# Gated cross-attention with a mixture of experts: inputs centred by a turning matrix of minus one, third queries behind the second exponential, GpSimd's power ahead of its last low parts

## The chip, the cores and the metric

The kernel runs on all 8 cores of one Trainium2 chip, one batch row of the input on each core. There is no exchange between the cores. The time is that of the slowest core, in microseconds; a profile is taken of one execution. TensorE is called PE in the rows, VectorE DVE, ScalarE ACT, GpSimd POOL and SyncE SP.

## What is computed

For each of 8 rows x (128 x 256) and its context y (128 x 256):

```
x = x + tanh(g_xattn) * attention(layernorm(x), y)     # 16 heads of 8 channels; keys = values = y
x = x + tanh(g_ffn)   * ffn(layernorm(x))
attention: weight = softmax(q^T k / sqrt(8)), a = weight v, per head, over 256 positions
ffn:  scores = softmax(h gate_weight^T), 8 experts in 4 groups; the 2 best groups, in them the 2 best experts
      routed = sum over experts of w * down(silu(gate h) * up h), width 176 each
      shared = down(silu(gate h) * up h), width 352
```

## The kernel before

**Precision.** Products that must be exact in float32 are made from float32r halves: each operand is split into a high part (rounded to float32r) and a low part (the rest), and three products are summed: high by high, high by low, low by high. Weights are split on the chip. For the gate and up weights (`wgu`, five blocks `BLOCKS`, a gate half and an up half each) GpSimd makes both parts (`high` L306, `low` L311), but ScalarE makes the high parts of the last block (L393). The down weights' high parts come from ScalarE (L396), their low parts from GpSimd in four pieces (L334). Other products on TensorE are plain float32, and each such matmul leaves two records in the trace.

**Attention.** Heads go in 8 pairs. For pair p, `scores(p)` (L628) multiplies queries and keys into one of two PSUM tiles; VectorE takes the maximum of each row (L455) and writes it, in a high and a low part, beside the queries (L461, L463). `shift(p)` (L636, L641) puts the queries, with the maxima transposed in, into the one bank `shifted`; it holds fillers (`busy`, L602) between its two steps for p below 4. ScalarE copies it (`shifted_queries`, L373, semaphore `m_done`). `less_maxima(p)` (L663) multiplies again, transposed, into the one tile `STP`, now with the maxima taken off, interleaved with the scores of pair p + 3; ScalarE makes the exponentials of it (`exponentials(p)`, L377), the last pair's in two halves. `values(g, c)` (L685) multiplies with the values, four heads at a time. The result of group g is copied to SBUF (`attention_copy`, L369 on ScalarE, L451 on VectorE for group 2) and turned by TensorE (`turn(g)`, L694). VectorE divides by the sum (L474, L476) into `aT`, features along the partitions of one half (`TC` = 2): 96 of 128 rows from the first three groups (k = 0), 32 from the last (k = 1).

**Residual and second layernorm.** The mean over the 256 columns is taken off by a matmul: `centre(k, v, first)` (L729) multiplies by I - 1/L and by -1/L, four products for each part k. It is done for the transposed input `xTsb`, which comes by a DMA of its own, and again for `aT`, both summed in `centred[k]`. VectorE copies that bank to `cT_hi` (L482) and subtracts for `cT_lo` (L486). In a bank of its own TensorE sums x (identity times `xtok`, L752) and the turned attention (L759); from it VectorE computes statistics (L496 to L500, `fve` is variance + eps) and copies x1 (L501). GpSimd raises `fve` to the power -1/2 (`frs`, L325) and makes three small values from it (L327, L328, L330). The layernorm's scale is applied behind the gate and up matmuls, through `frs`, `fhalf`, `shw` and `fsq`.

**Feed-forward.** `gate_up(j)` (L777) runs block j's gate half and up half, 6 matmuls each; within `gate_up(2)` stands `act_turn(0)` (L794). The router works on 8 columns beside block 0's gate: L505, L508, the exponential L402, then small VectorE steps. The tanh of block 0 (L407) needs `fhalf`, the product L564 needs `shw`. `act_turn(j)` transposes, `down(j)` (L808) multiplies by the down weights, waiting for the pieces of `wd_lo`. L596 adds x1, and SyncE writes the output.

**Order.** All of it is written by hand: every engine has one list of instructions, held together by semaphores, and an engine carries out its list in order. The lists of TensorE (from L700 on), ScalarE (L367 to L386), VectorE (L446 to L501), GpSimd (L313 to L335) and SyncE (L269 to L275) are all touched by the change. GpSimd's list before: power and small values stand behind the last low parts of block 4.

Of the kernel before, what the change touches and what calls it, by code (L numbers as in the profile page):

```python
# [22 lines left out]
TC = L // 128  # L23
# [23 lines left out]
C_ID, C_L4, C_L8, C_CENTRE = 0, 128, 144, 208  # L47
C_ALL = C_CENTRE + 128
# [37 lines left out]
def flamingo_kernel(nc, x, y, xT, yT, gates_in_dram, wgu_dram, wd_dram, consts, out):  # L86
    with ExitStack() as ctx:
# [15 lines left out]
        centre_own, centre_other = cst[:, C_CENTRE:C_CENTRE + 128], sb("centre_other", [128, 128])  # L103
# [24 lines left out]
        xTsb = sb("xTsb", [128, TC, W])  # L128
# [31 lines left out]
        with ExitStack() as attention:  # L160
# [13 lines left out]
        x_in, y_in, const_in, v_in, gates_in, xT_in = (  # L174
            sem(n) for n in ("x_in", "y_in", "const_in", "v_in", "gates_in", "xT_in"))
# [18 lines left out]
        st_mm, exp_done, av_mm, av_sb, av_t = (  # L194
            sem(n) for n in ("st_mm", "exp_done", "av_mm", "av_sb", "av_t"))
        a_rec, a_norm, c_mm, x1_mm, x1_sb = (
            sem(n) for n in ("a_rec", "a_norm", "c_mm", "x1_mm", "x1_sb"))
# [81 lines left out]

        @block.gpsimd  # L280
        def _(pool):
# [30 lines left out]

            for j in range(NB):  # L313
# [10 lines left out]
            pool.wait_ge(f_ve, 1)  # L324
            pool.tensor_tensor(frs[:, :], fve[:, :], mhalf[:, :], ALU.pow).then_inc(f_rstd, 1)  # L325
            pool.wait_ge(f_rstd, 1)
            pool.tensor_scalar(fhalf[:, :], frs[:, :], 0.5, 1.0, ALU.mult, ALU.mult).then_inc(f_half, 1)  # L327
            pool.tensor_tensor(fsq[:, :], frs[:, :], frs[:, :], ALU.mult).then_inc(f_sq, 1)  # L328
            pool.wait_ge(f_sq, 1)
            pool.tensor_scalar(shw[:, :], fsq[:, :], 0.5, 1.0, ALU.mult, ALU.mult).then_inc(f_sh, 1)  # L330
# [7 lines left out]
        def _(act):  # L338
# [87 lines left out]
        def _(dve):  # L426
            dve.memset(idle[:, :].bitcast(F32), 0.0).then_inc(idle_set, 1)  # L427
            dve.memset(mxs[:, :, :, :].bitcast(F32), 0.0).then_inc(dve_set, 1)
            dve.memset(centre_other[:, :], -1.0 / L).then_inc(dve_set, 1)
# [19 lines left out]
            def attention_copy(g):  # L449
                dve.wait_ge(av_mm, g + 1)  # L450
                dve.tensor_copy(avsb[:, g, :], av_bank(g)).then_inc(av_sb, 1)  # L451
# [49 lines left out]
            dve.tensor_copy(x1[:, :], x1_bank).then_inc(x1_sb, 1)  # L501
# [97 lines left out]
        def _(pe):  # L599
# [45 lines left out]
            def less_maxima(p):  # L645

                ahead = p + 3 if p else PAIRS
# [42 lines left out]
            def turn(g):  # L690
                pe.wait_ge(av_sb, g + 1)
# [30 lines left out]
            scores(3)  # L722
            shift(2)

            def centre(k, v, first):
                tokens = tokens_of[k]
                for c in range(TC):
                    for n in range(TC):
                        mm = pe.matmul(centred[k][:, c, :], centre_own if n == c else centre_other[:, :], v[:, n, tokens],  # L729
                                       start=(first and c == n == 0), stop=(not first and c == n == TC - 1))  # L730
                return mm

            for p in range(1, PAIRS):
                less_maxima(p)
                if p >= 2:
                    values((p - 2) // TC, p % TC)
                if p + 2 < PAIRS:
                    shift(p + 2)
                if p == PAIRS - 2:
                    turn(0)  # L740
                    pe.wait_ge(dve_set, 2)
                    pe.wait_ge(xT_in, 16)
                    pe.wait_ge(const_in, 16)
# [7 lines left out]
            pe.wait_ge(x_in, 16)  # L751
# [137 lines left out]
```

## Time and profile before

| | us |
|---|---|
| median of 3 runs | 54.68 (54.46 to 54.7) |
| the profiled execution, own time | 54.83 |
| its span, slowest core (7) | 52.7 |
| spans of all cores | 51.2 to 52.7 |

| engine | busy us | share of the span |
|---|---|---|
| PE | 47.1 | 89% |
| POOL | 36.3 | 69% |
| DVE | 30.7 | 58% |
| ACT | 26.9 | 51% |

The chain of work that ended last, on core 7, by engine: POOL 46%, PE 21%, DMA 16%, DVE 6%. PE's busy share counts fillers too. The 2.1 us between a span and its own time lie ahead of the first and behind the last instruction. Times in the rows are counted from the start of a core's span, and the cores' spans don't start their work at the same point: what matters is each core's own order.

### The profile page before, as it was taken

How to read it: one execution, taken by the hardware profiler on the slowest of the kernel's cores; microseconds unless marked ns; L12 is line 12 of the kernel's file. 1: busy time of each engine (PE TensorE's matmuls, PEld its weight loads, DVE VectorE, ACT ScalarE, POOL GpSimd, SP SyncE). 2: the span in 40 equal slices, each digit the busy share in tenths (PEclk: the TensorE clock that was granted, in tenths of full speed). 3: DMA queues.
4: the chain of work that ended last, by engine and by line, in shares of the span. 5: the costliest groups of instructions: out<-in, count | busy, mean ns of one | idle time of the engine just before them, and what ended most of it. 6: DMA issues, size and time to landing. Idle time of an engine off the chain costs nothing.

```text
span 52.7 us, 1054 instructions; the slowest of 8 cores (51.2 to 52.7 us)
## 1 busy us (share of the span) xinstructions
PE 47.1 (89%) x387; PEld 38.8 (74%) x387; DVE 30.7 (58%) x89; ACT 26.9 (51%) x50; POOL 36.3 (69%) x42
## 2 busy tenths in 40 slices
PE   1999999998999998989999999999939999999900
PEld 1999767876985554548438999988639999999800
DVE  3307636999988999200133356503999997991330
ACT  0737468058197899795527999006406316323000
POOL 5509300069999999999999999998999999000000
PEclk9999999999999999999999999999999999999999
DMA  0580599999999999730000000000000000000002
GB/s 0 92 231 20 157 369 336 306 332 339 319 353 336 381 316 359 300 152 0 12 0 0 0 0 0 0 0 0 0 0 0 0 0 12 0 0 0 6 1 99
DMA packets 1877, 6.36 MB, mean 121 GB/s; under 512 B 336, under 2 KB 1104, under 8 KB 1744
## 3 DMA queue, kind: packets, MB, share of 16 engines
q1 hardware_dynamic: 1584, 6.16, 35.2%
q10 hardware_dynamic: 288, 0.13, 1.0%
q8 instruction: 3, 0.05, 0.4%
q14 instruction: 2, 0.02, 0.1%
HBM read 6.16 MB, written 0.13 MB: 119 GB/s over the span
## 4 chain that ended last, share of the span: by engine, by line
POOL 46%; PE 21%; DMA 16%; DVE 6%; SPq 3%; issue 2%; ACT 1%; POOLq 0%; ACTq 0%
POOL wgu_lo L311 32%; DMA wgu<-wgu_dram 16%; POOL wgu_hi L306 12%; PE MR L808 10%; PE S L777 5%; PE STP L777 2%; PE STP L794 2%; PE AV L794 1%; POOL frs L325 1%; DVE act_ L564 1%; DVE yo L596 1%; POOL vt L322 1%; ACT e L402 1%; SPq L272 1%; SPq L271 1%
## 5 line engine op out<-in xcount | busy, mean ns | idle before, releaser
L311 POOL TENSOR_TENSOR wgu_lo<-wgu,wgu_hi 128x512 fp32r<-128x512 f32 (+4 forms) x10 | 16.9, 1696 | 0.7
L455 DVE TENSOR_REDUCE S<-S 128x4 f32<-128x1024 f32 x8 | 9.8, 1230 | 1.1 <-PE S L628 0.9
L306 POOL TENSOR_SCALAR wgu_hi<-wgu 128x960 fp32r<-128x960 f32 (+4 forms) x8 | 6.6, 823 | 4.8 <-DMA wgu<-wgu_dram 4.8
L377 ACT ACTIVATE probs<-STP 128x1024 f32<-128x1024 f32 (+1 forms) x9 | 8.3, 931 | 2.5 <-PE STP L663 2.3
L334 POOL TENSOR_TENSOR wd_lo<-wd,wd_hi 128x1024 fp32r<-128x1024 f32 (+1 forms) x4 | 8.3, 2111 | 0.0
L602 PE MATMUL S<-idle 128*128 128x256 f32 x27 | 5.9, 388 | 1.2 <-DVE idle L427 1.2
L602 PEld LDWEIGHTS S<-idle 128*128 128x128 f32 x27 | 5.2, 287 | 1.4 <-DVE idle L427 1.2
L373 ACT ACTIVATE qm<-MR 64x256 fp32r<-64x256 f32 x8 | 3.0, 378 | 3.3 <-PE MR L641 3.2
L663 PE MATMUL STP<-qm,ks 32*128 32x256 f32 x32 | 4.0, 324 | 0.6 <-ACT probs L377 0.4
L628 PE MATMUL S<-ks,qs 32*128 32x256 f32 x32 | 4.0, 327 | 0.0
L602 PE MATMUL AV<-idle 128*128 128x256 f32 x26 | 4.0, 285 | 0.0
L777 PE MATMUL S<-wgu_hi,cT_hi 128*128 128x256 f32 (+3 forms) x16 | 3.9, 328 | 0.0
L685 PE MATMUL AV<-probs,vt 128*32 128x256 f32 x48 | 3.8, 391 | 0.0
L777 PE MATMUL S<-wgu_lo,cT_hi 128*128 128x256 f32 (+3 forms) x16 | 3.8, 318 | 0.0
L777 PE MATMUL S<-wgu_hi,cT_lo 128*128 128x256 f32 (+3 forms) x16 | 3.8, 317 | 0.0
L663 PEld LDWEIGHTS STP<-qm,ks 32*128 32x128 f32 x32 | 2.5, 183 | 1.5 <-issue 1.0
L602 PEld LDWEIGHTS AV<-idle 128*128 128x128 f32 x26 | 3.4, 189 | 0.1
L396 ACT ACTIVATE wd_hi<-wd 128x1024 fp32r<-128x1024 f32 (+1 forms) x4 | 3.5, 939 | 0.0
L636 PEld LDWEIGHTS MR<-qs,identr 128*128 128x128 f32 x8 | 1.5, 186 | 2.5 <-issue 1.2
L636 PE MATMUL MR<-qs,identr 128*128 128x256 f32 x8 | 3.1, 387 | 0.2
L451 DVE COPY avsb<-AV 128x256 f32<-128x256 f32 x1 | 0.4, 425 | 4.6 <-PE AV L685 4.6
L413 ACT ACTIVATE hT_hi<-STP 128x384 fp32r<-128x384 f32 (+1 forms) x3 | 1.6, 528 | 3.0 <-PE STP L794 3.0
(151 smaller groups left out, 103.3 us busy)
## 6 DMA issues: line engine op xcount, KB each, us to landing
wd<-wd_dram SPq DMA_DIRECT2D x1, 1792.0 KB, 17.3
wgu<-wgu_dram SPq DMA_DIRECT2D x2, 512.0 KB, 13.2
wgu<-wgu_dram SPq DMA_DIRECT2D x1, 960.0 KB, 10.3
wgu<-wgu_dram SPq DMA_DIRECT2D x1, 832.0 KB, 12.3
wgu<-wgu_dram SPq DMA_DIRECT2D x1, 712.0 KB, 8.3
cst<-consts_dram SPq DMA_DIRECT2D x1, 168.0 KB, 4.6
xn<-x_dram SPq DMA_DIRECT2D x1, 144.5 KB, 3.1
yn<-y_dram ACTq DMA_DIRECT2D x1, 128.0 KB, 3.4
```

What stands on the lines that cost most here:

```text
L306: pool.tensor_scalar(wgu_hi[:, c], wgu[:, c], 1.0, 1.0, ALU.mult, ALU.mult).then_inc(w_high[j], 1)
L311: pool.tensor_tensor(wgu_lo[:, c], wgu[:, c], wgu_hi[:, c].bitcast(F32), ALU.subtract).then_inc(w_low[j], 1)
L334: pool.tensor_tensor(wd_lo[:, c, :], wd[:, c, :], wd_hi[:, c, :].bitcast(F32), ALU.subtract).then_inc(wd_low, 1)
L377: act.activation(probs[:, 2 * p:2 * p + 2, c, :], STP[:, :, c, :], ACT.Exp).then_inc(exp_done, 1)
L455: dve.tensor_reduce(maxima_of(p), S[p % 2][:, :, :].rearrange("p h (c s) -> p (h c) s", s=L), AX.X, ALU.max, negate=True).then_inc(s_max, 1)
L602: pe.matmul(bank, idle[:, 0:128], idle[:, :], start=True, stop=True)
L628: return pe.matmul(S[p % 2][:, n, L * c:L * c + L], qs[r, g, 128 * c:128 * c + 128], ks[r, g, :], start=True, stop=True)
L636: pe.matmul(shifted, identr[:, :], qs[:, p // 2, :], start=True, stop=False)
L663: mm = pe.matmul(ST[n][:, c, :], ks[r, p // 2, 128 * c:128 * c + 128], qm[r, p // 2, :], start=True, stop=True)
L685: mm = pe.matmul(av_bank(g)[32 * i:32 * i + 32, :], vt[:, c, h, :], probs[:, h, c, :], start=(c == 0), stop=(c == TC - 1))
L777: mm = pe.matmul((up_bank if up else gate_bank)(j)[:, 0:width], tokens[:, c, :], w[:, c, :], start=(n == c == 0), stop=(n == 2 and c == TC ...
L808: mm = pe.matmul(y_bank, tokens[0:K, c, :], weights[0:K, c, :], start=(n == c == 0), stop=(n == 2 and c == NC - 1))
```

## The change

- **Input centring.** `centre` and the transposed input go, with its DMA. `centred_input(k)` multiplies `xc` (mean - x, already there for the queries) by -I: this turns it and gives (x - mean) transposed, two matmuls for each part. `less_attention(k)` subtracts the mean of the attention part, with a matrix of -1/L and both halves as moving data, two matmuls. The attention part itself is added by VectorE: `high_part` adds `aT` on the way to `cT_hi`, a new `whole_part` writes the sum back to PSUM, `low_part` subtracts from it. VectorE's order is now both high, both whole, both low parts.
- **Residual.** x is no longer multiplied by the identity; the residual bank holds only the turned attention, and its two transposes run within `gate_up(0)`, ahead of the wait for the low parts. VectorE adds x and writes x1 before the statistics.
- **Attention order.** `less_maxima(1)` (now without interleaved scores) and `scores(4)` come before `shift(2)`, and `shift(2)` and `shift(3)` follow each other. On ScalarE the second exponential comes before the copy of queries 2.
- **End of attention on PE.** `turn(1)` comes right behind `turn(0)`; both last `values` come before `turn(2)`; the fillers go.
- **GpSimd.** The power and its three small values come before the low parts of block 4.
- **SyncE.** The values' DMA is issued behind block 0 of the weights.

```diff
@@ sync
-            sp.dma_start(vtok[:, :, :], yT).then_inc(v_in, 16)
-            sp.dma_start(xTsb[:, :, :], xT).then_inc(xT_in, 16)
             for j in range(NB):
                 sp.dma_start(wgu[:, block_columns(j)], wgu_dram[:, block_columns(j)]).then_inc(w_in[j], 16)
+                if j == 0:
+                    sp.dma_start(vtok[:, :, :], yT).then_inc(v_in, 16)
@@ gpsimd
+            def row_scale():
+                pool.wait_ge(f_ve, 1)
+                pool.tensor_tensor(frs[:, :], fve[:, :], mhalf[:, :], ALU.pow).then_inc(f_rstd, 1)
...
             for j in range(NB):
                 pool.wait_ge(w_in[j], 16)
                 for up in range(2):
+                    if j == NB - 1 and not up:
+                        row_scale()
                     if j < HIGH_ON_POOL:
                         high(j, up)
                     low(j, up)
@@ scalar
-            shifted_queries(0)
-            exponentials(0)
-            shifted_queries(1)
-            for p in range(1, PAIRS - 1):
+            for p in range(2):
+                shifted_queries(p)
+                exponentials(p)
+            shifted_queries(2)
+            for p in range(2, PAIRS - 1):
                 shifted_queries(p + 1)
                 exponentials(p)
@@ vector
             def high_part(k):
                 dve.wait_ge(c_mm, k + 1)
-                dve.tensor_copy(cT_hi[:, :, tokens_of[k]], centred[k]).then_inc(c_high, 1)
+                dve.tensor_tensor(cT_hi[:, :, tokens_of[k]], aT[:, :, tokens_of[k]], centred[k], ALU.add).then_inc(c_high, 1)
+
+            def whole_part(k):
+                dve.tensor_tensor(centred[k], aT[:, :, tokens_of[k]], centred[k], ALU.add).then_inc(c_whole, 1)
 
             def low_part(k):
-                dve.wait_ge(c_high, k + 1)
+                dve.wait_ge(c_whole, k + 1)
...
             for k in range(2):
                 high_part(k)
+            dve.wait_ge(c_high, 2)
+            for k in range(2):
+                whole_part(k)
+            for k in range(2):
                 low_part(k)
 
             dve.wait_ge(x1_mm, 1)
-            dve.bn_stats(fst[:, :], x1_bank).then_inc(f_bn, 1)
+            dve.wait_ge(x_in, 16)
+            dve.tensor_tensor(x1[:, :], x1_bank, xtok, ALU.add).then_inc(x1_sb, 1)
+            dve.wait_ge(x1_sb, 1)
+            dve.bn_stats(fst[:, :], x1[:, :]).then_inc(f_bn, 1)
...
-            dve.tensor_copy(x1[:, :], x1_bank).then_inc(x1_sb, 1)
@@ tensor
             less_maxima(0)
             shift(1)
             scores(3)
+            less_maxima(1)
+            scores(4)
             shift(2)
-            def centre(k, v, first):
...
-            for p in range(1, PAIRS):
-                less_maxima(p)
-                if p >= 2:
-                    values((p - 2) // TC, p % TC)
+            shift(3)
+
+            def centred_input(k):
+                for c in range(TC):
+                    pe.matmul(centred[k][:, c, :], xc[:, 128 * c:128 * c + 128], negated[:, tokens_of[k]],
+                              start=(c == 0), stop=False)
+
+            def less_attention(k):
+                pe.wait_ge(a_norm, k + 1)
+                for c in range(TC):
+                    v = aT[:, c, tokens_of[k]]
+                    mm = pe.matmul(centred[k], less_mean[:, :], v.unsqueeze(1).to_broadcast([128, TC, v.shape[-1]]),
+                                   start=False, stop=(c == TC - 1))
+                mm.then_inc(c_mm, 1)
+
+            def residual():
+                for c in range(TC):
+                    mm = pe.transpose(x1_bank[:, 128 * c:128 * c + 128], aT[:, c, :], ident)
+                mm.then_inc(x1_mm, 1)
+
+            for p in range(2, PAIRS):
+                less_maxima(p, p + 3)
+                values((p - 2) // TC, p % TC)
                 if p + 2 < PAIRS:
                     shift(p + 2)
                 if p == PAIRS - 2:
                     turn(0)
-                    centre(0, xTsb, True)
-            turn(1)
-
+                    turn(1)
             values(GROUPS - 1, 0)
+            values(GROUPS - 1, 1)
             turn(2).then_inc(av_t, 1)
-            values(GROUPS - 1, 1)
-            centre(1, xTsb, True)
-            pe.matmul(x1_bank, ident, xtok, start=True, stop=False)
+            centred_input(1)
             turn(GROUPS - 1).then_inc(av_t, 1)
-            for k in range(2):
-                pe.wait_ge(a_norm, k + 1)
-                centre(k, aT, False).then_inc(c_mm, 1)
-                busy(2, ST[1][:, 0, :])
-            for c in range(TC):
-                mm = pe.matmul(x1_bank[:, 128 * c:128 * c + 128], aT[:, c, :], ident, start=False, stop=(c == TC - 1))
-            mm.then_inc(x1_mm, 1)
+            centred_input(0)
+            less_attention(0)
+            less_attention(1)
...
                         if n == 2 and j == 0 and up == 0:
+                            residual()
                             pe.wait_ge(c_low, 2)
```

## Rows read from the trace of the kernel before

**Rows 1.** Spans of the cores: us from first to last instruction, granted clock.

```profile
core 1: 52.4 us, clock 1.000
```

**Rows 2.** Timeline, core 7: start, us, engine, line, operation, tiles, [idle before it, releaser].

```profile
31.47 3.79 POOL L311 TENSOR_TENSOR wgu_lo<-wgu,wgu_hi 128x512 fp32r<-128x512 f32 x3
...
35.20 0.57 POOL L325 TENSOR_TENSOR frs<-fve,mhalf 128x1 f32<-128x1 f32 x1
...
39.09 0.44 PE L794 MATMUL AV<-cst,act_ 128*128 128x128 f32 x2 [0.97 <-DVE act_ L564]
```

**Rows 3.** Chain of work that ended last, core 1: start, us, what.

```profile
24.96 0.87 PE S L729 x8
...
28.71 1.01 PE AV L729 x8
29.72 0.51 PE STP L752 x2
...
33.16 4.57 PE S L777 x24
```

**Rows 4.** Timeline, core 7, shifts and less-maxima of pairs 1 to 3.

```profile
13.05 0.39 PE L636 MATMUL MR<-qs,identr 128*128 128x256 f32 x1
...
14.24 0.38 PE L663 MATMUL STP<-qm,ks 32*128 32x256 f32 x2
...
14.25 0.38 PE L628 MATMUL S<-ks,qs 32*128 32x256 f32 x2
...
14.35 0.38 ACT L373 ACTIVATE qm<-MR 64x256 fp32r<-64x256 f32 x1 [1.36 <-PE MR L641]
...
15.98 0.38 PE L663 MATMUL STP<-qm,ks 32*128 32x256 f32 x2
```

**Rows 5.** Timeline, core 7, the last pairs and the last group's way out.

```profile
22.79 0.50 PE L663 MATMUL STP<-qm,ks 32*128 32x256 f32 x4 [0.15 <-ACT probs L377]
...
23.34 1.03 ACT L377 ACTIVATE probs<-STP 128x1024 f32<-128x1024 f32 x1
...
25.02 0.50 PE L663 MATMUL STP<-qm,ks 32*128 32x256 f32 x4
...
25.56 1.08 ACT L377 ACTIVATE probs<-STP 128x512 f32<-128x512 f32 x2 [1.19 <-PE STP L663]
...
27.33 0.64 PE L685 MATMUL MR<-probs,vt 128*32 128x256 f32 x8
...
28.03 0.38 ACT L369 ACTIVATE avsb<-MR 128x256 f32<-128x256 f32 x1 [1.39 <-PE MR L685]
...
29.33 0.38 PE L694 MATMUL S<-cst,avsb 128*128 128x128 f32 x2
```

**Rows 6.** Timeline, core 7, high part, gates and statistics.

```profile
30.61 0.36 DVE L482 CAST cT_hi<-S 128x192 fp32r<-128x192 f32 x1 [0.40 <-PE S L729]
...
32.45 0.43 DVE L496 BATCH_NORM_STATS2 fst<-STP 128x6 f32<-128x256 f32 x1 [0.28 <-PE STP L759]
...
32.91 0.49 PE L777 MATMUL S<-wgu_hi,cT_lo 128*128 128x360 f32 x2
...
33.13 0.15 DVE L500 TENSOR_SCALAR fve<-fmv 128x1 f32<-128x1 f32 x1
```

**Rows 7.** Core 1: the line of fve (ns min/median/max, first and last start), then timeline.

```profile
L500 DVE TENSOR_SCALAR fve<-fmv x1: 154/154/154, 33.9 to 33.9; 128x1 f32<-128x1 f32 x1
...
34.92 0.57 POOL L325 TENSOR_TENSOR frs<-fve,mhalf 128x1 f32<-128x1 f32 x1
...
38.82 0.44 PE L794 MATMUL AV<-cst,act_ 128*128 128x128 f32 x2
```

**Rows 8.** Timeline, core 7: last three pieces of wd_lo, and the start of `down(3)`.

```profile
38.78 5.99 POOL L334 TENSOR_TENSOR wd_lo<-wd,wd_hi 128x768 fp32r<-128x768 f32 x3
...
47.83 0.48 PE L808 MATMUL MR<-wd_hi,hT_hi 128*128 128x256 f32 x2
```

**Rows 9.** Busy time by window, core 7: PE, PEld, DVE, ACT, POOL, granted clock, DMA.

```profile
37.00:39.00 2.00, 1.12 (x6) 0.76 (x5) 1.90 (x11) 0.50 (x1) 2.00 (x2) 1.00 0.00 0
```

More of the change, by code:

```diff
@@ L45 @@
 X_UNIT, X_ONES, X_ALL = L, L + ROW, L + ROW + 1
-C_ID, C_L4, C_L8, C_CENTRE = 0, 128, 144, 208
-C_ALL = C_CENTRE + 128
+C_ID, C_L4, C_L8, C_NEG = 0, 128, 144, 208
+C_ALL = C_NEG + 128
 def expert_segments(j):
@@ L83, with flamingo_kernel @@
 WD_PIECES = (slice(0, 4), slice(4, 7), slice(7, 10), slice(10, NC))
-def flamingo_kernel(nc, x, y, xT, yT, gates_in_dram, wgu_dram, wd_dram, consts, out):
+def flamingo_kernel(nc, x, y, yT, gates_in_dram, wgu_dram, wd_dram, consts, out):
     with ExitStack() as ctx:
@@ L102, in flamingo_kernel @@
         warm = sb("warm", [128, 1])
-        centre_own, centre_other = cst[:, C_CENTRE:C_CENTRE + 128], sb("centre_other", [128, 128])
+        negated = cst[:, C_NEG:C_NEG + 128]
+        less_mean = sb("less_mean", [128, 128])
         mhalf = sb("mhalf", [128, 1])
@@ L172, in flamingo_kernel @@
         MR = ps("MR", [128, 2, L])
-        x_in, y_in, const_in, v_in, gates_in, xT_in = (
-            sem(n) for n in ("x_in", "y_in", "const_in", "v_in", "gates_in", "xT_in"))
+        x_in, y_in, const_in, v_in, gates_in = (
+            sem(n) for n in ("x_in", "y_in", "const_in", "v_in", "gates_in"))
         w_in = [sem(f"w_in{j}") for j in range(NB)]
@@ L193, in flamingo_kernel @@
             sem(n) for n in ("s_mm", "s_max", "m_hi", "m_lo", "m_t", "m_done"))
[L194 to L197, printed above, removed]
+        st_mm, exp_done, av_mm, av_sb, third_sb, av_t = (
+            sem(n) for n in ("st_mm", "exp_done", "av_mm", "av_sb", "third_sb", "av_t"))
+        a_rec, a_norm, c_mm, c_whole, x1_mm, x1_sb = (
+            sem(n) for n in ("a_rec", "a_norm", "c_mm", "c_whole", "x1_mm", "x1_sb"))
         f_bn, f_mv, f_ve, f_rstd, f_half, f_sq, f_sh = (
@@ L311, in low @@
                 pool.tensor_tensor(wgu_lo[:, c], wgu[:, c], wgu_hi[:, c].bitcast(F32), ALU.subtract).then_inc(w_low[j], 1)
+            def row_scale():
+                pool.wait_ge(f_ve, 1)
+                pool.tensor_tensor(frs[:, :], fve[:, :], mhalf[:, :], ALU.pow).then_inc(f_rstd, 1)
+                pool.wait_ge(f_rstd, 1)
+                pool.tensor_scalar(fhalf[:, :], frs[:, :], 0.5, 1.0, ALU.mult, ALU.mult).then_inc(f_half, 1)
+                pool.tensor_tensor(fsq[:, :], frs[:, :], frs[:, :], ALU.mult).then_inc(f_sq, 1)
+                pool.wait_ge(f_sq, 1)
+                pool.tensor_scalar(shw[:, :], fsq[:, :], 0.5, 1.0, ALU.mult, ALU.mult).then_inc(f_sh, 1)
             for j in range(NB):
@@ L323, in _ @@
                                            tg[:, 0:1], 1.0, ALU.mult, ALU.mult).then_inc(vt_set, 1)
[L324 to L330, printed above, removed]
             pool.wait_ge(wd_in, 16)
@@ L450, in attention_copy @@
                 dve.wait_ge(av_mm, g + 1)
-                dve.tensor_copy(avsb[:, g, :], av_bank(g)).then_inc(av_sb, 1)
+                dve.tensor_copy(avsb[:, g, :], av_bank(g)).then_inc(third_sb, 1)
             def maxima(p):
@@ L643, in shift, with less_maxima @@
                 mm.then_inc(m_t, 1)
-            def less_maxima(p):
-                ahead = p + 3 if p else PAIRS
+            def less_maxima(p, ahead=PAIRS):
                 pe.wait_ge(m_done, p + 1)
@@ L690, in turn @@
             def turn(g):
-                pe.wait_ge(av_sb, g + 1)
+                if g == 2:
+                    pe.wait_ge(third_sb, 1)
+                else:
+                    pe.wait_ge(av_sb, min(g + 1, 3))
                 for c in range(TC):
@@ L722, in _ @@
             scores(3)
+            less_maxima(1)
+            scores(4)
             shift(2)
-            def centre(k, v, first):
-                tokens = tokens_of[k]
+            shift(3)
+            def centred_input(k):
                 for c in range(TC):
[L728 to L731, printed above, removed]
-            for p in range(1, PAIRS):
-                less_maxima(p)
-                if p >= 2:
-                    values((p - 2) // TC, p % TC)
+                    pe.matmul(centred[k][:, c, :], xc[:, 128 * c:128 * c + 128], negated[:, tokens_of[k]],
[14 more added lines that the diff above has]
+                values((p - 2) // TC, p % TC)
                 if p + 2 < PAIRS:
@@ L833, in constants @@
     c[:, C_L4:C_L4 + 16] = np.tril(np.ones((4, 4)), -1).reshape(1, 16)
-    c[:, C_CENTRE:C_CENTRE + 128] = np.eye(128) - 1.0 / L
+    c[:, C_NEG:C_NEG + 128] = -np.eye(128)
     c[:, C_L8:C_L8 + 64] = np.tril(np.ones((8, 8)), -1).reshape(1, 64)
```

11 lines of the change are left out of this document (4 added, 7 removed).

## The prediction

> **What bounds the kernel now.** I read the spans of the cores first, since the time is that of the slowest. Core 7 took 52.7 us, core 1 took 52.4, the others 51.2 to 52.1 [rows 1]. These two are late for different reasons, and both matter here.
>
> Core 7's chain of waits is GpSimd for 46% of the span. GpSimd turns out low parts of weights without a pause; the last three (second of block 3, both of block 4) run from 31.47 to 35.26, and only behind them stands the power that gives the row scale `frs`, at 35.20. The turn of block 0's activations (`act_turn(0)`) follows at 39.09, after TensorE had stood for 0.97 us [rows 2]. So from start of the power to turn is 3.89 us, and behind 39.09 TensorE runs on to the end.
>
> Core 1's chain is TensorE nearly all the way: the centring of the transposed input (8 records, 0.87 and 1.01 us), the identity product of x (0.51), then 24 gate and up matmuls without a hole [rows 3]. There the scale input `fve` was ready at 34.05 (33.9 + 0.15), the power started at 34.92, the turn at 38.82 [rows 7]. TensorE could have reached the turn about 0.1 earlier: from first gate matmul to turn is 5.80 us on cores 0, 4 and 6, where the scale is early, 5.91 on core 1 and 6.92 on core 7. An earlier power alone is therefore worth up to 1 us on core 7 and 0.1 on core 1. **What helps core 1 sets the new time**, and I cost the parts on core 7's rows, then carry the shifts to core 1.
>
> **Third queries behind the second exponential.** Before, TensorE runs `shift(2)` (13.05), then `less_maxima(1)` with `scores(4)` (14.24), `shift(3)`, `less_maxima(2)` (15.98) [rows 4]. The change lets `less_maxima(1)` go first, at 13.05, since it waits for the same copy of queries 1. The second exponential gains 1.2 us, but nothing waits for it alone. `shift(2)` and `shift(3)` now stand back to back, and they share one PSUM bank: `shift(3)` must wait until ScalarE has copied queries 2. A shift start to that copy's start is 1.30 (13.05 to 14.35), the copy 0.38, to the next shift 0.05; `shift(3)` to `less_maxima(2)` 1.20 [rows 4]. If `shift(2)` starts 0.66 after `less_maxima(1)`, `less_maxima(2)` comes at 13.05 + 0.66 + 1.73 + 1.20 = 16.64, which is 0.66 late; the bounds are 0.66 and 0.89. The 0.66 takes it that scores and less-maxima matmuls overlap as they do now in the interleaved form (start 14.24 and 14.25, next pair 0.22 later); 0.89 is two groups of 0.44 one after the other (the pitch of a group of four that stands alone). I take 0.66, the row's own form. The Trainium skill ("TensorE: Matmul & The Clock Gate", Part 3: Packing small matmuls) says that weight loads overlap running matmuls only if their row groups differ, and pairs 1 and 4 lie in different ones: by this rule 0.66, without it 0.89; the trace's 0.01 between the two kinds agrees.
> This delay isn't absorbed: from there each `less_maxima` waits for the exponential before (0.15 behind it) [rows 5], a loop of 1.72 us with no slack. Exponential 6 moves from 23.34 to 24.00. This part is a loss.
>
> **PE order around pair 7.** Centring of the input (0.87) stood between exponential 6, done at 24.37, and `less_maxima(7)` at 25.02. Now only `turn(0)` and `turn(1)` stand there, done before the exponential. So `less_maxima(7)` comes 0.14 behind 25.03, at 25.17, and the last exponential 0.54 later, at S = 25.71 where it was 25.56. Net of the loss: +0.15 (bounds +0.15 to +0.39).
>
> **From the last exponential to the gates**, by distances from S. Before: last values 1.77, ScalarE's copy of the last group 2.47 to 2.85, but `turn(3)` only at 3.77 to 4.15, behind centring (1.01) and identity product (0.51); high part 0 at 5.05, the gates' first low-activation matmul (32.91) 7.35 [rows 5, 6]. After:
> - `values(3,1)` no longer waits behind `turn(2)`: 1.20; the copy 1.90 to 2.28; `turn(2)` and two input matmuls fill that wait. `turn(3)` 2.50 to 2.88.
> - DVE: first 12 heads' reciprocal and product end at 2.96, last four at 3.45.
> - Input matmuls for part 0 until 3.20 (4 records of 0.11 to 0.13), then two products with the -1/L matrix, moving 2 x 96 columns: 4 records. The row for 256 columns is 0.26 a record (0.51 for two) and for 96 it is 0.11, so 192 columns lie between 0.11 and 0.26; I take 0.165, end 3.86, result 4.07. Part 1: 0.44 more, result 4.48.
> - High parts on DVE, 0.36 (192 columns) [rows 6] and 0.23: 4.10 to 4.75. The input added there, not copied, has no row; an addition from PSUM and SBUF (the low part, 0.36) is as long as the copy, so 0 more, at most 0.1. First gate matmul 4.85.
> - Now new: two whole parts and two low parts follow, 0.38, 0.25, 0.38, 0.23 by pitch, so lows are ready at 6.05, where TensorE, with 4 matmuls (0.74) and the two residual transposes (0.26), has come to 5.85: a stall of 0.28. Low matmuls at 6.13.
> Against 7.35 that is 1.22 earlier, less 0.08 for a fresh start of the pipeline, less the 0.15 of S: **1.0 us** (0.75 with the 0.89 bound).
>
> **The row scale.** x is now added on DVE before the statistics (0.42, the old copy of x1 that stood behind them), and this comes behind both lows: 6.08, statistics 6.52, and from there 0.83 to `fve` (32.45 to 33.28) [rows 6], so 7.35 from S, where it was 7.72. With S this is 0.2 earlier, in effect unchanged. The gain is the queue: GpSimd reaches the power once block 3 is done, at 32.74 or, if block 0's transfer lands earlier by its 0.93 earlier issue, 31.8. Both are ahead of `fve`, so the two DMAs taken from or moved on SyncE's queue cost and bring nothing here; the values' transfer is needed only once block 0's first low part is done, 2.6 us after its landing.
> Core 1: fve at 34.05 - 0.22 = 33.83, power 0.12 to 0.19 behind, turn at 33.98 + 3.89 = 37.87. By TensorE: 38.70 - 1.0 = 37.70. The later one decides: 38.82 - 37.87 = **0.95 us gained on core 1**, span 51.45. Core 7: 33.28 - 0.22 + 0.15 + 3.89 = 37.10 for 39.09, span 50.7. Core 1 stays behind.
>
> **GpSimd after the power.** Power to next work is 1.24 (35.20 to 36.44), two low parts 2.56, four pieces of `wd_lo` 8.33. They end 12.13 behind the power's start; `down(3)` needs the last at turn + 8.74 [rows 8] = power + 12.63. The cover is 0.5 us; the first piece, 6.19 behind the power, has 0.4 against `down(0)`, which starts 2.7 behind the turn.
>
> **Sum.** Slowest core 52.7 to 51.45: 54.83 - 1.25 = 53.58 us against the profiled execution's own 54.83; 0.15 less against the median 54.68: 53.4. I add 0.1 for five new semaphore steps of some 0.02 each: **53.5 us**, 2.2% faster.
>
> **The rivals.**
> 1. *The early phase costs more or the end gives less.* The loss is 0.89, not 0.66, the 192-column product costs 0.26 a record, additions 0.1 more: 0.23 + 0.38 + 0.2 = 0.8 of 1.2 gone, 54.3. For: two shifts in a row are a new pattern. Against: each length has a row. 0.17.
> 2. *It does nothing for the slowest core.* The slowest core is one that is late from its start (core 1), its DVE chain from last exponential to `fve` gets longer by the moved addition and the wait for lows, and this decides in place of TensorE: 54.5, no change. 0.10.
> 3. *GpSimd becomes the bound.* If its pieces run over the 0.4 to 0.5 us of cover, `down` waits; 0.3 over gives 53.8. It is inside the range; 0.08.
> 4. *Slower: TensorE's clock.* The fillers between the two centring steps go and stalls come near 15 us and ahead of the gates. If the granted clock fell to 1.2 GHz for half of the 24 matmuls' 4.57 us [rows 3], that costs 2.3 us: 55.8. It decides from 1.2 us of added matmul time on. Against it: with TensorE only 1.12 of 2.00 us busy around the 0.97 us gap the granted clock stayed 1.00, that is 2.4 GHz [rows 9]. 0.07.
> 5. *Better:* both starts come early on all cores, or the last stage packs as on core 7: 52.8. 0.08.
> The forecast has 0.50.
>
> **How the numbers follow.** The range reaches from rival 5 to just past rivals 1 and 2: 52.8 to 54.6. A measurement here tells apart about 0.5% (0.27 us). Faster by more than that (below 54.41): forecast, 1 in most of its spread, 3 and 5, together 0.80. Same: 2 and the rest of 1, 0.12. Slower: 4 and an overrun of 1, 0.08.
>
> **What would show it.** Right: second exponential about 1.2 us earlier against the start of scores, the third 0.66 later; S within 0.4; first gate matmul 4.8 to 5.0 behind S; a short stall ahead of the low-activation matmuls; the power 0.1 to 0.2 behind `fve` on every core; no gap above 0.3 ahead of `act_turn(0)`. Wrong: a loss above 0.9 in the early phase; DVE between c_mm and `fve` above 3.4 us; a granted clock below 1 in the gates; `down` waiting for `wd_lo`; core 1's kind no longer the slowest.

## The result, and the profile after

| | before | changed |
|---|---|---|
| median, us | 54.57 (54.38 to 54.70) | 53.17 (53.01 to 53.26) |
| ratio | | 0.9743 [0.9701, 0.9785] |
| profiled execution, own time | 54.83 | 53.26 |
| its span, slowest core | 52.7 (core 7) | 51.1 (core 6) |
| spans of all cores | 51.2 to 52.7 | 50.3 to 51.1 |

The chip has a second, slower state in some executions: the ratios, here and below, leave out the executions that were taken for it, while the times in us are medians over all.

The change saves 1.4 us, 2.6%, where 2.2% was forecast. The page of the changed kernel, busy times and share of the chain by engine:

```profile
PE 45.3 (89%) x363; PEld 37.1 (73%) x363; DVE 30.9 (61%) x91; ACT 26.9 (53%) x50; POOL 36.3 (71%) x42
PE 68%; ACT 13%; DVE 9%; issue 3%; POOL 1%; ACTq 0%; POOLq 0%
```

GpSimd is as busy as before (36.3 us), but its share of the chain fell from 46% to 1%: the same work stands elsewhere in its list. The timeline of core 6, the slowest, at the places of rows 4:

```profile
13.86 0.38 PE L677 MATMUL STP<-qm,ks 32*128 32x256 f32 x2
13.97 0.39 PE L643 MATMUL S<-ks,qs 32*128 32x256 f32 x2
...
14.40 0.38 PE L651 MATMUL MR<-qs,identr 128*128 128x256 f32 x1
14.62 0.88 PE L617 MATMUL AV<-idle 128*128 128x256 f32 x6
...
16.14 0.38 PE L651 MATMUL MR<-qs,identr 128*128 128x256 f32 x1 [0.47 <-ACT qm L377]
16.36 0.87 PE L617 MATMUL AV<-idle 128*128 128x256 f32 x6
...
17.33 0.39 PE L677 MATMUL STP<-qm,ks 32*128 32x256 f32 x2
...
26.41 1.08 ACT L381 ACTIVATE probs<-STP 128x512 f32<-128x512 f32 x2 [0.68 <-PE STP L677]
```

`less_maxima(1)` is at 13.86 and `less_maxima(2)` at 17.33. Between them stand two shifts, each with six fillers (L617, 0.88 and 0.87), and the second shift waits for ScalarE's copy of the first (0.47). The same timeline from the last exponential (S = 26.41) to the turn, the places of rows 5, 6 and 2:

```profile
29.45 0.89 PE L754 MATMUL S<-aT,less_mean 128*128 128x192 f32 x4
...
30.37 0.35 DVE L488 TENSOR_TENSOR cT_hi<-aT,S 128x192 fp32r<-128x192 f32 x1 [0.69 <-PE S L754]
30.76 0.22 DVE L488 TENSOR_TENSOR cT_hi<-aT,AV 128x64 fp32r<-128x64 f32 x1
31.02 0.36 DVE L491 TENSOR_TENSOR S<-aT,S 128x192 f32<-128x192 f32 x1
31.04 0.60 PE L799 MATMUL S<-wgu_hi,cT_hi 128*128 128x360 f32 x2 [0.31 <-DVE cT_hi L488]
...
31.29 0.22 DVE L491 TENSOR_TENSOR AV<-aT,AV 128x64 f32<-128x64 f32 x1
...
31.42 0.35 DVE L495 TENSOR_TENSOR cT_lo<-S,cT_hi 128x192 fp32r<-128x192 f32 x1
...
31.69 0.21 DVE L495 TENSOR_TENSOR cT_lo<-AV,cT_hi 128x64 fp32r<-128x64 f32 x1
31.80 0.38 PE L760 MATMUL STP<-cst,aT 128*128 128x128 f32 x2
31.96 0.59 PE L799 MATMUL S<-wgu_hi,cT_lo 128*128 128x360 f32 x2
...
32.22 0.42 DVE L510 TENSOR_TENSOR x<-STP,xn 128x256 f32<-128x256 f32 x1 [0.32 <-PE STP L760]
...
33.36 0.15 DVE L516 TENSOR_SCALAR fve<-fmv 128x1 f32<-128x1 f32 x1
...
33.66 0.55 POOL L315 TENSOR_TENSOR frs<-fve,mhalf 128x1 f32<-128x1 f32 x1 [2.78 <-DVE fve L516]
...
37.53 0.44 PE L816 MATMUL AV<-cst,act_ 128*128 128x128 f32 x2 [0.26 <-DVE act_ L579]
```

The first gate matmul comes 4.63 behind S, where it was 6.61 (turn at 39.09, less the 6.92 from gate to turn, less S at 25.56 [rows 2, 5]), the first low-activation matmul 5.55, where it was 7.35. GpSimd now sits idle for 2.78 us until `fve` is there and starts the power 0.15 behind it. TensorE's idle time ahead of the turn is 0.25 to 0.30 on all eight cores, where core 7 had 0.97. The chain that ended last on core 6 (start, us, what) shows what came in GpSimd's place:

```profile
32.22 0.43 DVE x L510
...
32.68 0.44 DVE fst L512
...
33.66 0.56 POOL frs L315
...
34.50 0.46 ACT e L407 x2
...
36.98 0.50 DVE act_ L579
37.53 0.44 PE AV L816 x2
```

The turn waits for a relay from engine to engine: the addition of x and the statistics on VectorE, the power on GpSimd, the router's exponential on ScalarE, the product on VectorE again. The relay starts on TensorE: the addition of x stands 0.32 us until the two residual transposes (L760) are done, which come behind the first four gate matmuls. TensorE works at gate and up matmuls beside it and runs out of work only for the last 0.26 us.

### The profile page after: what moved, and what is told of

Its sections match the earlier page's. It is cut to its first block, busy times and chain, and to the rows that moved or that the text cites. A ratio compares the mean times of both kernels' runs of the same rounds, so it can differ in the third digit from the quotient of the medians.

```text
span 51.1 us, 1009 instructions; the slowest of 8 cores (50.3 to 51.1 us)
## 1 busy us (share of the span) xinstructions
PE 45.3 (89%) x363; PEld 37.1 (73%) x363; DVE 30.9 (61%) x91; ACT 26.9 (53%) x50; POOL 36.3 (71%) x42
## 3 DMA queue, kind: packets, MB, share of 16 engines
q1 hardware_dynamic: 1440, 6.03, 36.3%
## 4 chain that ended last, share of the span: by engine, by line
PE 68%; ACT 13%; DVE 9%; issue 3%; POOL 1%; ACTq 0%; POOLq 0%
PE S L617 12%; PE MR L830 10%; ACT probs L381 9%; PE S L799 7%; PE STP L677 7%; PE AV L617 5%; PE S L643 3%; PE MR L651 3%; PE S L711 2%; ACT qm L377 2%; PE STP L799 2%; PE AV L699 2%; PE MR L699 2%; PE STP L816 2%; PE STP L621 2%
## 5 line engine op out<-in xcount | busy, mean ns | idle before, releaser
L617 PE MATMUL S<-idle 128*128 128x256 f32 x27 | 6.4, 413 | 1.2 <-DVE idle L432 1.2
L617 PEld LDWEIGHTS S<-idle 128*128 128x128 f32 x27 | 5.7, 311 | 1.5 <-DVE idle L432 1.2
L617 PE MATMUL AV<-idle 128*128 128x256 f32 x26 | 4.0, 285 | 0.0
L617 PEld LDWEIGHTS AV<-idle 128*128 128x128 f32 x26 | 3.4, 188 | 0.1
L799 PEld LDWEIGHTS S<-wgu_hi,cT_hi 128*128 128x128 f32 x16 | 2.7, 189 | 0.5 <-DVE cT_hi L488 0.5
```

The source lines that it names most:

```text
L617: pe.matmul(bank, idle[:, 0:128], idle[:, :], start=True, stop=True)
L799: mm = pe.matmul((up_bank if up else gate_bank)(j)[:, 0:width], tokens[:, c, :], w[:, c, :], start=(n == c == 0), stop=(n == 2 and c == TC ...
```

## The experiments

Unless a diff says otherwise each kernel is the changed one with the edit shown. Ratios are to the kernel before on the same chip; the executions of different experiments ran on different chips, so kernels are compared by their ratios.

**1. `order_undone`: the attention order alone taken back.**

```diff
-            less_maxima(1)
-            scores(4)
             shift(2)
+            less_maxima(1, 4)
             shift(3)
```

(and ScalarE's copy of queries 2 ahead of the second exponential again)

> The changed kernel with the attention order of before: shift(2), then less_maxima(1) interleaved with scores(4), then shift(3) on TensorE, and queries 2 copied ahead of the second exponential on ScalarE; all else as changed. Theory (the reorder is a loss that the loop of less_maxima and exponential carries to the end): start of less_maxima or shift(2) to less_maxima(2) falls from 3.47 to 2.93 us on each core, every later exponential comes 0.54 earlier, and the time falls by about 0.5 us, to 52.65 (ratio to the kernel before 0.965, where the whole change has 0.974). Rival (the earlier second exponential pays, or the loss is absorbed further on): 53.2 or more, ratio 0.974 or above.

Measured: 52.73 us, 0.9638 [0.9594, 0.9682]. Timeline of its core 1:

```profile
13.84 0.39 PE L650 MATMUL MR<-qs,identr 128*128 128x256 f32 x1
...
16.79 0.38 PE L676 MATMUL STP<-qm,ks 32*128 32x256 f32 x2
```

From the step behind the copy of queries 1 (the shift, 13.84) to `less_maxima(2)` 2.95, against 3.47 in the changed kernel. These 0.52 us are still there at the last exponential, which comes 12.02 us behind that step (core 1), against 12.55. So the loop of exponentials carries the loss to the end, as the prediction said, and the new order costs about 1.0% of the time.

**2. `before_order`: the kernel before with this order alone.**

> The kernel before, with the new attention order alone (second less_maxima and its exponential first, shift(2) and shift(3) back to back, queries 3 copied behind the second exponential). Theory: less_maxima(2) and all behind it 0.54 us later on every core; cores that GpSimd holds don't show it, the cores that TensorE bounds do: 54.8, ratio 1.003 to 1.010. Rival (the order only loses together with the rest of the change): ratio 0.995 to 1.000.

Measured: 54.95 us, 1.0004 [0.9971, 1.0036]; nearer to the rival, though the interval just reaches the theory's 1.003. The loss is there: on core 7 `less_maxima(1)` at 13.17, `less_maxima(2)` at 16.64, 3.47 apart. The time hardly shows it. On core 7 GpSimd still holds the turn back: it comes at 39.19, behind 0.41 us of idle time where there had been 0.97, and the power doesn't come later for a later attention. On core 6 TensorE has no idle time ahead of the turn and pays for the loss: the turn is at 39.28, where core 1 of the kernel before, which started about as late, had it at 38.82. So the cores that TensorE bounds have moved up to where the core held by GpSimd already was. The same 0.5 us costs 1% or next to nothing, by what ends last.

**3. `fill_moved`: new order, but without the fillers in the two shifts; four stand between them.**

```diff
-                if p < 4:
-                    busy((6, 4, 6, 6)[p], AV[:, 1, :])
+                if p < 2:
+                    busy((6, 4)[p], AV[:, 1, :])
@@
             shift(2)
+            busy(4, AV[:, 1, :])
             shift(3)
```

> The changed kernel without the 6 filler matmuls inside shift(2) and the 6 inside shift(3); 4 fillers stand between the two shifts instead, where TensorE waits for the copy of queries 2. Theory: the back-to-back shifts are the cost, and two times 0.71 us of it are fillers; the copy then waits for the second exponential, so less_maxima(1) to less_maxima(2) falls from 3.47 to 2.7 us, the time by 0.7 to 52.5, ratio 0.961; granted clock 1.00 throughout. Rival (the fillers hold the clock): the granted clock falls behind 16 us, matmuls at 1.2 GHz, time above 53.2.

Measured: 52.10 us, 0.9533 [0.9497, 0.9568]. Timeline of core 1:

```profile
13.85 0.39 PE L677 MATMUL STP<-qm,ks 32*128 32x256 f32 x2
...
14.39 0.39 PE L651 MATMUL MR<-qs,identr 128*128 128x256 f32 x1
...
14.78 0.69 PE L617 MATMUL AV<-idle 128*128 128x256 f32 x4
15.73 0.39 PE L651 MATMUL MR<-qs,identr 128*128 128x256 f32 x1 [0.26 <-ACT qm L377]
...
16.22 0.38 PE L677 MATMUL STP<-qm,ks 32*128 32x256 f32 x2
```

2.37 for 3.47, 1.1 us or 2.1% of the time, where 0.77 us had been expected. So the fillers that stand in the path of a shift are the larger part of what the two shifts in a row cost; one wait for a copy, 0.26 us, is left. The clock stayed at 1.00.

**4. `order_undone_nofill`: 1 and 3 together, the four fillers ahead of `shift(3)`.**

> The changed kernel with the attention order of before, and the 12 fillers inside shift(2) and shift(3) taken out; 4 stand between less_maxima(1) and shift(3). Theory (the new order costs only because fillers stand in both of the shifts that now follow each other): copy of queries 1 to less_maxima(2) is 2.36 us, as with the new order without those fillers (2.37), so both orders are equal: 52.1, ratio 0.950 to 0.957. Rival (the new order is worth something in itself once the fillers are out): 52.5 or more here.

Measured: 51.89 us, 0.9482 [0.9445, 0.9518], 0.5 points below 3, with intervals that overlap: by the time alone the two orders can't be told apart without the fillers. The trace still has a difference: on core 1 the step behind the copy of queries 1 is at 13.57 and `less_maxima(2)` at 15.73, 2.16 us where 2.36 had been expected and 3 has 2.37. So the new order seems to lose 0.2 us even then, and brings nothing.

**5. `fill_moved_first4`: 3 with four fillers instead of six in `shift(0)`.**

> The run with the fillers of shift(2) and shift(3) moved (52.1 us), with 4 fillers instead of 6 in shift(0), where the maxima are ready 0.2 us before the fillers end. Theory: everything behind is 0.2 earlier, 51.9, ratio 0.947 to 0.953. Rival (the first exponential or VectorE's maxima hold the start): 52.1, ratio 0.953.

Measured: 52.05 us, 0.9502 [0.9460, 0.9544]. Neither against 3 nor against 4 is there a difference that can be told: the intervals overlap. A gain from taking out these two as well isn't shown.

**6. `before_power`: the kernel before with the power ahead of block 4's low parts, nothing else.**

```diff
             for j in range(NB):
                 pool.wait_ge(w_in[j], 16)
                 for up in range(2):
+                    if j == NB - 1 and not up:
+                        row_scale()
```

(`row_scale()` is the power with its three small values, taken from their place behind the loop)

> The kernel before, with one part of the change alone: GpSimd's power and small values ahead of block 4's low parts. Theory: each core's turn of block 0 then comes at the later of first gate matmul + 5.80 us (TensorE without a hole) and power + 3.88; core 7 falls from 39.09 to 38.0, but core 1 only from 38.82 to 38.71, and core 1's kind sets the time: 54.2 to 54.4, ratio to the kernel before 0.993 to 0.997. Rival (the power's place is the main gain): 53.5 or less, ratio 0.98.

Measured: 54.37 us, 0.9890 [0.9852, 0.9929], somewhat more than expected. Every core has its turn at 38.07 to 38.70 without idle time ahead of it, so the new bound is TensorE. The move alone is worth 1.1%.

**7. `power_last`: the changed kernel with the power behind the last low parts again.**

```diff
-                    if j == NB - 1 and not up:
-                        row_scale()
@@
+            row_scale()
             pool.wait_ge(wd_in, 16)
```

> The changed kernel with GpSimd's power and its three small values back behind the low parts of block 4; DMA order as changed. Theory: the power can then start no earlier than 24.27 us behind the first high part of block 0. In the changed kernel that high part starts at 8.8 to 9.4 on seven cores (power at 33.1 to 33.7, where it is now 32.8 to 33.7) and at 10.0 on one (34.3 instead of 33.3). So it costs 0 to 0.5 us on most cores and up to 1.0 on a core whose block 0 lands late; the time is 53.4 to 53.9, ratio 0.977 to 0.987. Rival (the power's place in the queue is what made the gain of 1.4 us): 54.3 or more, ratio 0.995.

Measured: 53.95 us, 0.9850 [0.9805, 0.9894]; the power's place is worth 1.1 points here too. On core 4 the power stands behind low parts until 34.11 and the turn waits 1.43:

```profile
31.61 2.55 POOL L311 TENSOR_TENSOR wgu_lo<-wgu,wgu_hi 128x512 fp32r<-128x512 f32 x2
34.11 0.56 POOL L315 TENSOR_TENSOR frs<-fve,mhalf 128x1 f32<-128x1 f32 x1
...
37.99 0.44 PE L815 MATMUL AV<-cst,act_ 128*128 128x128 f32 x2 [1.43 <-DVE act_ L578]
```

Two of its six executions took 54.90 and 55.01 us and don't count in the ratio. In each of them a single core was late (52.7 and 52.9 us), with a mean granted clock of 0.96, which is what experiment 9 shows on its late cores. There is no trace of these two executions, so that the cause is the same one is not shown.

**8. `dma_undone`: the old transfers (values ahead of block 0, and a second 128 x 256 transfer where the transposed input's was).**

```diff
+            sp.dma_start(vtok[:, :, :], yT).then_inc(v_in, 16)
+            sp.dma_start(extra[:, :, :], yT).then_inc(extra_in, 16)
             for j in range(NB):
                 sp.dma_start(wgu[:, block_columns(j)], wgu_dram[:, block_columns(j)]).then_inc(w_in[j], 16)
-                if j == 0:
-                    sp.dma_start(vtok[:, :, :], yT).then_inc(v_in, 16)
```

> The changed kernel with the transfers as before (values ahead of block 0, and a 128 KB transfer into a tile that nothing reads where the transposed input stood); the power stays ahead of block 4's low parts. Theory: GpSimd reaches the power 21.8 us behind its first high part, at 32.7 at the latest, ahead of or level with fve on every core, so nothing changes: 53.2, ratio 0.972 to 0.978. Rival (the landing of block 0 still counts, or the queue's two transfers cost by themselves): 53.6 or more.

Measured: 53.25 us, 0.9675 [0.9634, 0.9716]. With the power ahead of block 4 the transfers' order brings nothing; idle time ahead of the turn was 0.26 to 0.29 on seven cores. On core 0, whose first high part came last (11.19), the power was held 0.43 us and the turn stood for 0.56; that core didn't set the time.

**9. `power_last_dma`: 7 and 8 together, so only the attention order and its rewritten end are left of the change.**

> As the run with the power last, and in addition SyncE's transfers as before: the values ahead of block 0, and a second transfer of 128 KB into a tile that nothing reads where the transposed input stood. Theory: block 0 lands up to 0.9 us later, the first high part starts at 9.2 to 10.9, the power at up to 35.2, and GpSimd is the bound of the slowest core as it was: turn of block 0 at 39.1, span 52.7, time 54.4 to 54.7, ratio 1.0, though the whole attention end is shorter. Rival (the transfers cost nothing, since the time depends on TensorE and VectorE): as the run with the power last, 53.4 to 53.9.

Measured: 55.93 us, 1.0280 [1.0218, 1.0341]: **slower than before**, and 1.2 us above the upper end of what was expected. The ratio and its interval rest on one of the eight executions, but all eight lie at 55.37 to 56.30 us, where the kernel before had 54.33 to 54.91 on that chip; by the medians the ratio is 1.026. Timeline of core 1, then its windows (us; PE, PEld, DVE, ACT and POOL busy; granted clock; DMA):

```profile
30.00 0.60 PE L799 MATMUL S<-wgu_hi,cT_hi 128*128 128x360 f32 x2 [0.31 <-DVE cT_hi L488]
...
34.56 0.55 POOL L316 TENSOR_TENSOR frs<-fve,mhalf 128x1 f32<-128x1 f32 x1
...
38.44 0.69 PE L816 MATMUL AV<-cst,act_ 128*128 128x128 f32 x2 [2.22 <-DVE act_ L579]
```

```profile
37.00:38.00 1.00, 0.00 (x0) 0.00 (x0) 0.93 (x6) 0.00 (x0) 1.00 (x1) 1.00 0.00 0
38.00:39.00 1.00, 0.56 (x3) 0.57 (x4) 1.00 (x4) 0.00 (x0) 1.00 (x2) 0.65 0.00 0
39.00:40.00 1.00, 1.00 (x5) 0.95 (x5) 0.90 (x5) 0.84 (x2) 1.00 (x2) 0.50 0.00 0
40.00:41.00 1.00, 1.00 (x4) 0.95 (x3) 1.00 (x4) 0.04 (x1) 1.00 (x1) 0.50 0.00 0
41.00:42.00 1.00, 1.00 (x7) 1.00 (x6) 0.90 (x4) 0.00 (x0) 1.00 (x2) 0.64 0.00 0
42.00:43.00 1.00, 1.00 (x11) 1.00 (x10) 0.97 (x4) 0.47 (x1) 1.00 (x1) 1.00 0.00 0
```

The gates start at 30.00, but the power is still held until 34.56. TensorE runs out of work and stands for 2.22 us, and then its granted clock falls to half, 1.2 GHz, until past 41. The same happened on cores 0 and 5, with 1.89 and 2.17 us idle; on core 7, with 1.58, the clock stayed at 1.00. The span's end is 15.1 us behind the turn on cores 0, 1 and 5, and 13.5 to 13.7 on the others. The windows from 38 to 42 lack 0.35 + 0.50 + 0.50 + 0.36 = 1.7 us of full pace, of which a part lies in the idle time. That is the excess.

**10. `power_last_dma_fill`: 9 with ten fillers ahead of the turn's wait.**

```diff
             def act_turn(j):
+                if j == 0:
+                    busy(10, AV[:, 1, :])
                 pe.wait_ge(act_done, j + 1)
```

> The kernel with the power last and the old transfers, which measured 55.93 us, and in addition 10 filler matmuls on TensorE (about 1.2 us) ahead of its wait for the turn of block 0, where it stood idle for 0.8 to 2.2 us. The fillers lie in a hole, so by the order of work alone they bring nothing. Theory (the 1.4 us beyond the forecast are TensorE's clock, granted at 1.2 GHz for 3 to 4 us behind a hole of 1.9 to 2.2 us): no fall of the granted clock at 39 to 43 us, time 54.3 to 54.7, ratio 0.995 to 1.003. Rival (something else is slow there, such as GpSimd or the down stage): 55.5 or more.

Measured: 55.03 us, 1.0015 [0.9980, 1.0050]. Core 1, timeline and a window:

```profile
39.30 0.44 PE L818 MATMUL AV<-cst,act_ 128*128 128x128 f32 x2 [1.18 <-DVE act_ L579]
```

```profile
40.00:41.00 1.00, 1.00 (x8) 0.99 (x7) 0.90 (x6) 0.66 (x2) 1.00 (x2) 1.00 0.00 0
```

The wait is still there (the power comes 2.24 us behind `fve` here, in 9 it was 2.08), the fillers do nothing useful, and 2.4 to 2.6% comes back. The clock stays at 1.00 (in the next microsecond too) and the end is 13.6 behind the turn. No core's mean clock was below 0.99 in any of the twelve executions. The fillers change nothing but what TensorE did before the turn, so the clock was the cause of the excess; without it a shorter attention behind a power held this long is worth nothing.

**11. `stats_without_x`: the statistics leave x out, so VectorE's addition is off the path to `fve` (x1 is added behind it).**

```diff
-            dve.tensor_tensor(x1[:, :], x1_bank, xtok, ALU.add).then_inc(x1_sb, 1)
-            dve.wait_ge(x1_sb, 1)
-            dve.bn_stats(fst[:, :], x1[:, :]).then_inc(f_bn, 1)
+            dve.bn_stats(fst[:, :], x1_bank).then_inc(f_bn, 1)
```

> The changed kernel, but the second layernorm's statistics are taken of the turned attention alone, before x is added (x is left out of the statistics; it is added behind them). Theory (the chain low parts, x1, statistics, power, router decides when block 0 is turned, and TensorE's own work comes only 0.26 us behind it): fve 0.44 us earlier against the last exponential, the gap of 0.25 to 0.30 us ahead of the turn of block 0 closes, time 0.25 to 0.3 less than the changed kernel's: ratio 0.966 to 0.972. Rival (TensorE's own work decides already): no change, 0.974.

What this kernel computes is no longer the layernorm that is asked for; it serves to measure the path. Measured: 52.44 to 52.92 us in the three executions behind the ratio, 0.9641 [0.9585, 0.9698]. On core 1 the first gate matmul is at 30.79 and the turn at 36.87 with no idle time:

```profile
36.87 0.41 PE L815 MATMUL AV<-cst,act_ 128*128 128x128 f32 x2
```

6.08 between them, against 6.49 in the changed kernel (31.04 to 37.53). So the relay through `fve` decides there, by 0.41 us; a row's idle time of 0.26 tells less than that.

**12. `best`: 4, with four fillers in `shift(0)`; the residual before the low parts; and block 0's gate and up products with high activations ahead of the wait for the low ones.**

```diff
             for k in range(2):
                 high_part(k)
-            dve.wait_ge(c_high, 2)
-            for k in range(2):
-                whole_part(k)
-            for k in range(2):
-                low_part(k)
...
             dve.bn_stats(fst[:, :], x1[:, :]).then_inc(f_bn, 1)
+            dve.wait_ge(c_high, 2)
+            for k in range(2):
+                whole_part(k)
+            for k in range(2):
+                low_part(k)
@@ gate_up(0)
+                    residual()
+                    products(0, (0, 1))
+                    products(1, (0, 1))
+                    pe.wait_ge(c_low, 2)
+                    products(0, (2,)).then_inc(gu_mm, 1)
+                    products(1, (2,)).then_inc(gu_mm, 1)
```

> A version put together from what the runs showed: attention order of before without the 12 fillers in shift(2) and shift(3) (51.9 us), 4 fillers instead of 6 in shift(0), and the second layernorm's chain ahead: the two residual transposes run before the wait for the high parts, VectorE adds x and takes the statistics before the whole and low parts, and TensorE runs all four high-activation pairs of block 0, gate and up, before it waits for the low parts. Theory (the chain to the power decides by 0.4 us, TensorE's own work comes next): fve 0.35 us earlier against the first gate matmul or the last exponential, TensorE 0.2 later by a stall for the low parts, together 0.2 gained, and 0.15 by the fillers: 51.55, ratio 0.940 to 0.947. Rival (the stall for the low parts eats the gain): 51.9, ratio 0.948 or above.

Measured: **51.38 us (51.17 to 51.52), 0.9387 [0.9355, 0.9418]**, the best of all. Timeline of core 3, the slowest, with S at 25.00:

```profile
29.63 0.60 PE L794 MATMUL S<-wgu_hi,cT_hi 128*128 128x360 f32 x2
...
31.31 0.91 PE L794 MATMUL S<-wgu_hi,cT_lo 128*128 128x360 f32 x4
...
31.38 0.15 DVE L514 TENSOR_SCALAR fve<-fmv 128x1 f32<-128x1 f32 x1
...
31.68 0.55 POOL L315 TENSOR_TENSOR frs<-fve,mhalf 128x1 f32<-128x1 f32 x1 [0.49 <-DVE fve L514]
...
35.80 0.38 PE L825 MATMUL AV<-cst,act_ 128*128 128x128 f32 x2
```

`fve` ends 6.53 behind S instead of 7.10, the low parts are late by 0.3 us without harm, as four high products cover them, and the turn has no idle time ahead of it. From first gate matmul to turn it is 6.17. GpSimd is close to being the bound again: on core 0 the power comes 0.99 us behind `fve` and the turn stands for 0.45. Against experiment 4 (0.9482) the three added edits are worth about 1 point together; they were not run apart.

## Why the prediction was right, and where it was off

The range held the time, and the sign and the main mechanism were right: the power's place in GpSimd's list and a shorter end of attention pay together. Several terms were off in size, nearly all to the same side: 53.5 is 0.33 above the 53.17 measured, a little more than the 0.27 that the prediction says can be told apart. Numbers in brackets are those of the experiments.

- **What was the bound.** Right. An earlier power alone gives 1.1% (6) and then TensorE decides, as the prediction read from 5.80 us between gate and turn. The earlier gates alone give nothing with the old transfers (10: 1.0015; 9: slower) and 1.5% with the new ones (7), which bring GpSimd to the power sooner. So each half of the change needs the other for its full worth: one takes away the wait for GpSimd, the other the work of TensorE that is the bound behind it. From 0.9890 with the power alone (6), the new end of attention brings the time to 0.9638 (1), and the new order gives 1.0 points back: 0.9743.
- **The attention order.** Right as a loss, off in size: 0.54, not 0.66. The step "if `shift(2)` starts 0.66 after `less_maxima(1)`" failed: it starts 0.54 after (13.86, 14.40), since the scores begin only 0.11 behind the less-maxima and run among them. The trace of before had this already, on core 7, where the next shift follows `less_maxima(1)` (14.24 in rows 4) by 0.54, so the 0.66 called "the row's own form" was a misreading:

```profile
14.78 0.39 PE L636 MATMUL MR<-qs,identr 128*128 128x256 f32 x1
```

The rest of that sum, 1.73 and 1.20, holds (14.40 to 17.33 is 2.93). The Trainium skill ("TensorE: Matmul & The Clock Gate", Part 3: Packing small matmuls) says that weight loads overlap running matmuls only where the row groups differ. The trace agrees: 0.54 is nearer to the 0.66 taken with that overlap than to the 0.89 without it, and even below it.
- **The last exponential.** From `less_maxima(1)` to S it was 12.55; before, from the step in its place (`shift(2)`, 13.05) to S, 12.51. So S is 0.04 later, not 0.15, and the 0.12 by which the order's loss was put too high explains it.
- **The end of attention.** First gate matmul 4.63 behind S for 4.85, high part 3.96 for 4.10. The term "0.38, 0.25, 0.38, 0.23 by pitch, so lows are ready at 6.05 [...] a stall of 0.28" was mis-sized: the whole and low parts start 0.27, 0.13 and 0.27 apart, each before the one ahead has ended, and the lows are ready at 5.49. There is no such stall, and the low-activation matmul comes at 5.55, not 6.13. Pitches taken from rows where each step waits for the one before are too long for steps that wait for nothing.
- **The scale.** x1 5.81 for 6.08, `fve` ready at 7.10 for 7.35, power 0.15 behind it and turn 3.87 behind the power, for 0.12 to 0.19 and 3.89. The prediction had x1 wait for both lows; it waits 0.32 for the residual transposes on TensorE, which end at 5.8 (the prediction's own sum had 5.85), behind lows that are ready earlier than it had them. Experiment 12 takes that wait away. That VectorE's relay takes over from TensorE's list as what ends last was foreseen, by 0.17; it is 0.41 (11). Rival 2 had this relay decide with no gain at all; it does decide, but the turn on core 6 is at 37.53 where core 7 had 39.09.
- **The sum.** Span 51.1 where 51.45 stood. The scale's 0.25 and S's 0.11 are the most of that difference, and the 0.1 added for semaphore steps wasn't there: 53.17 measured, 53.5 said. The slowest core was 6; like core 1 in the kernel before it is late from its start (its five fillers behind the keys took 1.27 us, on cores 1 and 7 0.79).
- **The transfers.** That the two DMAs "cost and bring nothing here" is what 8 shows with the power moved. It isn't so in general: with the power last, the largest hole ahead of the turn in the trace is 2.2 us with the old transfers and 1.4 with the new ones, and the ratio is 1.028 against 0.985 (9, 7). Of these 4.3 points some 2.6 are the clock, which 10 gives back; the other 1.65 (1.0015 against 0.9850) go with the later power.
- **GpSimd's cover.** `wd_lo` ended at 45.72 and `down(3)` began at 46.27, 0.55 for the 0.5 said. Rival 3 did not come.
- **Rival 4.** In the changed kernel the granted clock was 0.994 to 1.000 on all cores. But the mechanism is real, in another place than I put it: not in early stalls, but where the attention is shortened, the power is not moved and the transfers are the old ones. Its time there, 55.93, is near the 55.8 that I gave for another stretch; that is chance.

What stays open: how much of the gain comes from input centring by -I and how much from the order at the end, which were only run together; what made one core late in two executions of 7; and why some cores start late.

## What to carry to other kernels

Ask of every shortened stretch what waits at its end. If another engine holds the next step, the time saved becomes a hole, and a hole can cost more than it took: here a kernel whose attention ended about 2 us sooner ran 2.6 to 2.8% slower than before until the hole was filled or the held instruction moved. In an engine's hand-written list, an instruction of 0.6 us that others wait for belongs ahead of work whose own readers have cover. And fillers that keep the clock up are to be put where TensorE waits anyway, never inside a step that a loop waits for: taking twelve out of two shifts, with four put where TensorE waits, saved 1.1 us here.

## What the runs showed of the hardware

- **The clock falls after a hole.** Behind idle times of TensorE of 1.89, 2.17 and 2.22 us (9) the granted clock went to one half, 1.2 GHz, for about 3 us; behind 1.58 (9), 1.43 (7) and 1.18 us (10) it stayed at 1.00. It cost 1.4 to 1.6 us.
- **Independent VectorE steps overlap.** Additions of 192 and 64 columns last 0.36 and 0.22 us, yet the next step, which doesn't need their result, started 0.27 and 0.13 later.
- **Plain float32 product with 192 moving columns:** four records in 0.72 (29.45 to the next part at 30.17), 0.18 each, where 0.165 was taken between the rows for 96 and 256 columns.
